# A message-passing layer in double blocks of 250 nodes, gathered from a table of linear maps of h

### Which function is being tuned?

```python
h = relu(layernorm(x))
xj0, xj1 = split(h[dst]); e0, e1 = edge_attr[:, 3:4], edge_attr[:, :3]
m0 = (xj0 * e0 @ wm000 + (xj1 . e1) @ wm110 / sqrt(3)) / sqrt(96)      # . sums over the 3 components
m1 = ((xj0 @ wm011) (x) e1 + (xj1 @ wm101) * e0) / sqrt(96)
msgs = merge(m0 + xj0 @ lm0 / 8, m1 + xj1 @ lm1 / sqrt(32))
a0, a1 = split(segment_sum(msgs, src, 3125))
u0 = (a0, h0 through wu000) + (a1 . h1 through wu110) / sqrt(3), scaled
u1 = (h0, a1 through wu011) + (h1, a0 through wu101), scaled
out = x + h + merge(u0 + h0 @ lu0 / 8, u1 + h1 @ lu1 / sqrt(32))
```

### What does the change do?

The table that is gathered holds, for each node, the sum part h@lm (160), the part B = h@(wm000, wm101) that the edge scalar multiplies (160), S = h0@wm011 (32) and the vectors of h (96): 448 numbers instead of 160. It is made in the first stage by TensorE, copied by ScalarE and stored; x + h + h@lu is made there too. In the second stage ScalarE scales B by the edge scalar, VectorE adds it, multiplies S and the edge vectors and adds those products too; TensorE sums 192 numbers an edge for two blocks of 125 nodes at once (250 columns of O). 26 lists instead of 27, 13 double blocks instead of 25 in the sorting, 217 steps instead of 237. In the third stage only the 32 vector products are still transposed and multiplied by weights; 16 rows of the sum over kinds go to GpSimd instead of 19.

```diff
+    NS = -(-NB // 2)
-    PP, T, W, SPLIT = 116, 16, 8, 2
+    PP, T, W, SPLIT = 121, 16, 8, 2
...
-    GH, GD, GR, GV = 0, D, 2 * D, 2 * D + 3 * M0
-    GW = GV + M1
+    ZB, ZS, ZH, TW = D, 2 * D, 2 * D + M1, 2 * D + M1 + V
+    ZW = TW + V
+    GW = D + M1
...
# first stage, sorting: every tile with NB columns has NS; G is [P, NS, 2 * GW]
-        OH = eb("block_one_hot", [PP, HT, NHL, NB])
+        OH = eb("block_one_hot", [PP, HT, NHL, NS])
...
+        def turned_after(i):
+            return [b for b in range(NB) if 4 + b * (NL - 6) // NB == i]
...
# first stage, ScalarE
+                def copy_turned(b):
+                    slot = b % 2
+                    act.wait_ge(s["h_turned"], b + 1)
+                    if b >= 2:
+                        act.wait_ge(s["tab_ready"], b - 1)
+                        act.wait_ge(h0T_stored[slot], 16 * (b // 2))
+                    act.activation(hT[:, slot, :], psH[0:M0, 0:B], ACT.Copy).then_inc(s["hT_copied"], 1)
+                    act.activation(h1T[:, slot, :], psH[0:V, 128:128 + B], ACT.Copy).then_inc(s["hT_copied"], 1)
+                def copy_table(b):
...
+                    act.activation(tab[:, slot, :], psTab[0:B, slot, 0:ZH], ACT.Copy).then_inc(s["tab_copied"], 1)
+                    act.activation(hx_sb[:, b, 0:M0], psTab[0:B, slot, ZH:ZH + M0], ACT.Copy).then_inc(s["x_added"], 1)
+                    act.activation(hx_sb[:, b, M0:D].rearrange("p (u k) -> p u k", k=3),
+                                   psTab[0:B, slot, ZH + M0:512].rearrange("p (k u) -> p u k", k=3), ACT.Copy
+                                   ).then_inc(s["x_added"], 1)
...
# first stage, TensorE
+                def turn_block(b):
...
+                    pe.transpose(psH[0:V, 128:128 + B], h_sb[:, b, M0:D], ident[0:B, 0:B])
+                    pe.transpose(psH[0:M0, 0:B], h_sb[:, b, 0:M0], ident[0:B, 0:B]).then_inc(s["h_turned"], 1)
+                def multiply_block(b):
+                    slot = b % 2
+                    pe.wait_ge(s["hT_copied"], 2 * b + 2)
...
+                    pe.matmul(to[:, 0:2 * D].rearrange("p (i f) -> p i f", i=2)[:, :, 0:M0], h0,
+                              U0[:, 0:2 * M0].rearrange("p (i f) -> p i f", i=2), start=True, stop=True)
+                    pe.matmul(to[:, 0:2 * D].rearrange("p (i f) -> p i f", i=2)[:, :, M0:D], h1,
+                              U1[:, 0:2 * V].rearrange("p (i f) -> p i f", i=2), start=True, stop=True)
+                    pe.matmul(to[:, 2 * D:ZH], h0, U0[:, 2 * M0:2 * M0 + M1], start=True, stop=True)
+                    pe.matmul(to[:, ZH:ZH + M0], h0, U0[:, 2 * M0 + M1:], start=True, stop=False)
+                    pe.matmul(to[:, ZH:ZH + M0], ident[0:B, 0:B], hx_sb[:, b, 0:M0], start=False, stop=True)
+                    pe.matmul(to[:, ZH + M0:512], h1, U1[:, 2 * V:], start=True, stop=False)
+                    pe.matmul(to[:, ZH + M0:512].rearrange("p (k u) -> p k u", k=3), ident[0:B, 0:B],
+                              hx_sb[:, b, M0:D].rearrange("p (u k) -> p k u", k=3), start=False, stop=True
+                              ).then_inc(s["tab_ready"], 1)
...
                 for i in range(NL):
                     sum_list(i)
                     if i > 0:
                         turn_list(i - 1)
+                    for b in turned_after(i):
+                        if b > 0:
+                            multiply_block(b - 1)
+                        turn_block(b)
                 turn_list(NL - 1)
+                multiply_block(NB - 1)
...
# second stage, GpSimd
-                            Z[:, slot, j, 0:D], None, h_dram,
+                            Z[:, slot, j, 0:TW], None, table,
...
# second stage, ScalarE: three products a tile become one
-                        act.activation(Z[:, slot, j, GD:GD + D], Z[:, slot, j, GH:GH + D], ACT.Copy,
-                                       scale=rec_all[:, t, 5:6]).then_inc(q["edge_products"], 1)
-                        for k in range(1, 3):
...
+                        act.activation(Z[:, slot, j, ZB:ZS], Z[:, slot, j, ZB:ZS], ACT.Copy,
+                                       scale=rec_all[:, t, 5:6]).then_inc(q["edge_products"], 1)
...
# second stage, TensorE
+                    for i in range(2):
+                        to = gp[0:B, slot % NPART, i * GW:(i + 1) * GW]
+                        for j in range(GT):
+                            of = O[:, slot, j, i * B:(i + 1) * B]
+                            last = pe.matmul(to, of, Z[:, slot, j, 0:GW], start=j == 0, stop=j == GT - 1)
...
# second stage, VectorE, products(g)
-                    dve.tensor_tensor(O[:, slot, :, :], nodes[:, None, :].broadcast_to([P, GT, B]),
-                                      c[:, :, 0:1].broadcast_to([P, GT, B]), ALU.is_equal).then_inc(q["products"], 1)
+                    for j in range(GT):
+                        dve.tensor_scalar(O[:, slot, j, :], nodes[:, :], rec_all[:, g * GT + j, 0:1], None, ALU.is_equal
+                                          ).then_inc(q["one_hots"], 1)
                     dve.wait_ge(gathered[slot], 16 * GT * (turn + 1))
...
-                    dve.tensor_tensor(zs[:, :, GR:GR + M0], zs[:, :, 0:M0], c[:, :, 2:3].broadcast_to([P, GT, M0]),
-                                      ALU.mult).then_inc(q["products"], 1)
+                    dve.tensor_tensor(rv[:, h, :, :, :], zs[:, :, ZH:TW].rearrange("p j (k u) -> p j k u", k=3),
+                                      vecs, ALU.mult).then_inc(q["rv_step"], 1)
+                    dve.tensor_tensor(zs[:, :, TW:ZW].rearrange("p j (k u) -> p j k u", k=3),
+                                      zs[:, :, None, ZS:ZH].broadcast_to([P, GT, 3, M1]), vecs, ALU.mult
+                                      ).then_inc(q["products"], 1)
+                    dve.wait_ge(q["edge_products"], GT * (g + 1))
+                    dve.tensor_tensor(zs[:, :, 0:D], zs[:, :, 0:D], zs[:, :, ZB:ZS], ALU.add).then_inc(q["products"], 1)
                     dve.wait_ge(q["rv_step"], g + 1)
+                    dve.wait_ge(q["products"], 4 * g + 2)
+                    dve.tensor_reduce(zs[:, :, D:GW], rv[:, h, :, :, :].rearrange("p j k u -> p j u k"), AX.X, ALU.add
+                                      ).then_inc(q["products"], 1)
+                    dve.tensor_tensor(zs[:, :, M0:D], zs[:, :, M0:D], zs[:, :, TW:ZW], ALU.add
                                       ).then_inc(q["products"], 1)
...
# third stage
-        WP = 19
+        WP = 16
...
-                        for c in range(4):
-                            pe.transpose(psA[:, 0, c * B:(c + 1) * B], Gs[:, slot, c * P:(c + 1) * P], idn)
-                        last = pe.transpose(psA[0:GREST, 1, 0:B], Gs[:, slot, 4 * P:GW], idn)
+                        last = pe.transpose(psA[0:M1, 1, 0:B], Gs[:, slot, D:GW], idn)
...
-                        for c in range(NCH):
-                            k = P if c < NCH - 1 else GREST
-                            last = pe.matmul(psA[0:B, 0, 0:D], GT_[0:k, slot, c, :], Wm[0:k, c, :],
-                                             start=c == 0, stop=c == NCH - 1)
+                        pe.matmul(psA[0:B, 0, 0:D], idn, Gs[:, slot, 0:D], start=True, stop=False)
+                        last = pe.matmul(psA[0:B, 0, 0:M0], vT[:, slot, :], W110[:, :], start=False, stop=True)
```

More of the change, by code:

```diff
@@ L42, in gnn_layer @@
     HALF_L = NLP // 2
-    LB = NLP * NB
-    assert HALF_L * NB <= 512
+    LB = NLP * NS
+    assert HALF_L * NS <= 512
     SHIFT = 512
@@ L104, in gnn_layer @@
             "lists_built", "combos_marked", "products_by_pool_built", "lists_summed", "sums_copied_out", "lists_turned", "lists_staged", "var_ready", "std_ready",
[L105 to L108, removed]
+            "norm_ready", "h_ready", "h_stored", "gblk_ready", "gblk_stored", "gblk_loaded", "ranked", "rows_spread",
+            "U_zeroed", "U_loaded", "U_scaled", "U_ready", "h_turned", "hT_copied", "tab_ready", "tab_copied", "x_added")}
         h0T_stored = [sem(f"h0T_stored{i}") for i in range(2)]
@@ L143, in gnn_layer @@
         winh = eb("winh", [PP, EC])
[L144 to L155, removed]
+        cw = eb("cw", [P, NLP, NS])
+        cwT = eb("cwT", [P, NS, NLP])
+        winend = eb("winend", [P, NLP, NS])
+        gi = eb("gi", [P, NS, NLP])
+        delta = eb("delta", [P, NLP, NS])
+        ws26 = eb("ws26", [P, NLP, NS + 1])
+        E26 = eb("E26", [P, NLP, NS + 1])
+        X2 = eb("X2", [PP, NL, 2, NS])
+        mask_lb = eb("mask_lb", [P, NLP, NS])
+        mask_bl = eb("mask_bl", [P, NS, NLP])
+        small = eb("small", [P, 10, NS])
+        gsm = eb("gsm", [P, NJ, NS + 2])
         gsm_i = eb("gsm_i", [P, NJ], i32)
@@ L158, in gnn_layer @@
         dest = eb("dest", [P, SPLIT, NLP], i32)
-        ZCOL = 948
-        assert DUMP * WREC % (P * ZCOL) == 0 and ZCOL % REC == 0 and ZCOL // REC + 23 * (P - 1) <= N
+        ZCOL, ZSTEP = 372, 24
+        assert DUMP * WREC % (P * ZCOL) == 0 and ZCOL % REC == 0 and ZCOL // REC + ZSTEP * (P - 1) <= N
```

(150 more changed lines are left out.)

202 lines of the change are left out of this document (71 added, 131 removed).

### Where does the old version spend its time?

How to read it: one execution, slowest core, us unless ns; L and a number is a source line. 1 busy time by engine, 2 the same in 40 slices (tenths; PEclk the granted TensorE clock), 3 DMA queues, 4 the chain that set the end, 5 groups by cost and what they waited for, 6 DMA issues and landing times. The chain is left out here.

```text
span 1234.5 us, 21911 instructions
## 1 busy us (share of the span) xinstructions
PE 1010.5 (82%) x6195; PEld 749.3 (61%) x6195; DVE 981.7 (80%) x1611; ACT 773.3 (63%) x2720; POOL 933.1 (76%) x744
## 2 busy tenths in 40 slices
PE   0157886388888888888888887979999999999998
PEld 0057886366565656666665665656666666666665
DVE  8999994777777777777777766766999999999997
ACT  1003410466667667777776675756888888888883
POOL 2025876777777777777777777748999999999996
PEclk9668888699999999999999999997999999999998
DMA  6000020952322222222222224213333333333330
GB/s 151 0 2 8 12 76 14 107 130 69 74 69 75 69 72 70 73 69 72 71 72 68 73 71 106 65 46 71 81 79 79 79 79 79 79 79 79 79 79 8
DMA packets 90231, 84.33 MB, mean 68 GB/s; under 512 B 54502, under 2 KB 78808, under 8 KB 90156
## 3 DMA queue, kind: packets, MB, share of 16 engines
q1 hardware_dynamic: 65676, 43.29, 16.8%
q0 software_dynamic: 24480, 40.19, 13.3%
HBM read 75.84 MB, written 7.58 MB: 68 GB/s over the span
## 5 line engine op out<-in xcount | busy, mean ns | idle before, releaser
L805 PE MATMUL G_part<-Z,O 128*125 128x272 f32 x1896 | 482.5, 405 | 123.5 <-DVE G L840 69.1
L694 POOL DMA_INDIRECT Z<-h_dram,idx x474 | 458.3, 967 | 145.2 <-issue 138.6
L805 PEld LDWEIGHTS G_part<-Z,O 128*125 128x125 f32 x1896 | 348.1, 191 | 243.8 <-DVE Z L832 159.8
L741 ACT ACTIVATE Z<-Z,rec_all 128x160 f32<-128x160 f32 x474 | 198.9, 420 | 184.1 <-DMA Z<-h_dram,idx 183.4
L745 ACT ACTIVATE Z<-Z,rec_all 128x64 f32<-128x64 f32 x948 | 270.8, 333 | 0.0
L971 ACT ACTIVATE pairs<-agg,hs 125x64 f32<-125x64 f32 x784 | 201.6, 336 | 0.0
L840 DVE TENSOR_TENSOR G<-G,G_part 125x544 f32 x237 | 168.7, 712 | 8.6 <-PE G_part L805 7.7
L826 DVE TENSOR_TENSOR rv<-Z,rec_all 128x192 f32<-128x192 f32 x237 | 84.8, 358 | 94.8 <-DMA Z<-h_dram,idx 94.3
L367 PE MATMUL list_sums<-work 116*96 116x128 f32 x864 | 111.4, 295 | 58.4 <-DVE work L514 51.6
L1140 POOL TENSOR_TENSOR q<-hs,agg 125x1024 f32<-125x1024 f32 x75 | 142.3, 1925 | 17.2 <-ACT agg L958 15.1
L823 DVE TENSOR_TENSOR O<-node_numbers,rec_all 128x250 f32<-128x250 f32 x237 | 98.4, 415 | 63.0 <-issue 55.7
(11 more groups left out here) (165 smaller groups left out, 1333.3 us busy)
## 6 DMA issues: line engine op xcount, KB each, us to landing
hb<-h0t_dram SPq DMA_DIRECT2D x50, 500.0 KB, 5.5
Z<-h_dram,idx POOLq DMA_INDIRECT x474
hx_sb<-in_x SPq DMA_DIRECT2D x1, 1750.0 KB
h_dram<-h_sb SPq DMA_DIRECT2D x1, 1750.0 KB
hblk<-h_dram SPq DMA_DIRECT2D x25, 70.0 KB
hs<-h_dram SPq DMA_DIRECT2D x25, 70.0 KB
out<-res SPq DMA_DIRECT2D x25, 70.0 KB
rec_dram<-zeros SPq DMA_DIRECT2D x1, 1422.0 KB, 10.7
```

The costliest lines, as they stand in the source:

```text
L694: pool.indirect_dma_start(Z[:, slot, j, 0:D], None, h_dram, bass.IndirectOffsetOnAxis(ap=idx[:, t:t + 1], axis=0)).then_inc(gathered[slot] ...
L741: act.activation(Z[:, slot, j, GD:GD + D], Z[:, slot, j, GH:GH + D], ACT.Copy, scale=rec_all[:, t, 5:6]).then_inc(q["edge_products"], 1)
L805: last = pe.matmul(gp[0:B, slot % NPART, i, 0:HALF], O[:, slot, j, :], Z[:, slot, j, i * HALF:(i + 1) * HALF], start=j == 0, stop=j == GT - 1)
```

### What were the times without the change?

| | us |
|---|---|
| time, median of 3 runs | 1236.65 (1236.1 to 1236.8) |
| the profiled execution's own time | 1236.59 |
| its span in the trace | 1234.5 |
| busy: PE, DVE, ACT, POOL | 1010.5, 981.7, 773.3, 933.1 |
| HBM read | 75.84 MB |

### Did it help?

Change in run time: +4.4%.

The changed kernel takes 1290.57 us (median of 4 runs, 1285.86 to 1296.03) against 1236.38 us before: the ratio is 1.0445, 95% interval 1.0401 to 1.049. It is slower by about 54 us.

What follows compares the result with a forecast made beforehand. Three stretches were summed apart: gathering bound by VectorE, lists by TensorE, the update by a loop of GpSimd's addition and VectorE's sums. 1236.7 - 18 + 20 - 25 gave about 1214 us, range 1165 to 1265.

Steps and rivals of the forecast that it cites:

- the right limit: Gathering: VectorE becomes the limit instead of GpSimd; lists: TensorE, already busy 111 us, gets more work, about 50 us.
- VectorE's step: Gathering: VectorE's instructions per step grow from about 1.8 to 2.7 us, so 217 steps take 586 us.
- 599 - 586: Gathering: 237 steps at GpSimd's 2.53 us before, against 217 at VectorE's 2.7 us after; called 15 to 20 us less.
- it entered 18: Gathering: the saving used in the sum for the whole kernel, 18 us off 1236.7.
- all such waits: Gathering: "a drain or two" in VectorE's step, listed with register loads of 0.2 us within the 2.7 us.
- The 25: Lists: VectorE's block operations halve, the longest from 11.4 to about 5.7 us, some 25 us in all ahead of the lists.
- the forecast's +20: Lists: 50 us more on TensorE, VectorE's 25 us less and a smaller clearing of G end the stretch some 20 us later.
- Forecast -25: Update: 16 rows instead of 19 save 0.9 us a block, about 23 us over 25, and 2 us at the start.
- a loop: Update: GpSimd's addition and VectorE's sums behind it form a loop of 15.4 us; fewer rows cut 4.05 to 3.4, 2.05 to 1.75.
- The way to the other side: Whole kernel: list round trips stall +50 us, VectorE's step 2.95 us (+41), update 25 off: about 1303 us; slower 0.32.

Runs made afterwards that it cites:

- with fixed places: Kernel before without VectorE's register loads, each step's sum going to a block fixed when the program is built: 1230.47 us against 1235.6 (ratio 0.9952).

### Why was the prediction wrong?

The forecast was 1214 us, faster with a chance of 0.64; the kernel took 1290.6, outside the range of 1165 to 1265. In gathering and in the lists it had named the right limit and priced it too low, both times towards faster; in the update its size was right.

**The main cause.** The kernel became slower because VectorE now sets the pace of gathering, at 2.95 us a step against GpSimd's 2.51 before, and because TensorE's products for the table set the pace of the lists. The first costs 37 us although there are 217 steps instead of 237, the second 39 us net of what the smaller sorting saves; the update gives 22 us back. With VectorE's register loads alone taken out the changed kernel took 1235.5 us, no longer slower than the kernel before; with its addition of B alone taken out it took 1219.0; with most of the table's products alone taken out, 1247.9. With the rows that are gathered cut from 1792 to 640 bytes it took 1290.9: the bytes are not the cause.

**Gathering: the terms of VectorE's step were too small.** The forecast put the step at 2.7 us, register loads and waits included, and so 586 us. Measured are 2.66 us without the loads and 2.95 with them: 0.25 x 217 = 54 us missed, most of the forecast's error of 77. (Its own figures give 599 - 586 = 13 us less than before; it entered 18.) Three terms carry it, by about 0.1 us each.
- The register loads. Every eighth step VectorE loads eight block numbers, the places of the next sums in G, into registers, and its other work pauses. The forecast took 0.2 us a step for this. A pause is 2.2 us on average, 0.27 us a step. In the kernel before, the same loads taken out gave 5 us, because VectorE had some 0.7 us a step to spare and caught up after each pause; in the changed kernel they gave 55. A cost that is hidden behind another engine becomes a cost in full the moment its own engine sets the pace.
- The comparisons for O. The forecast scaled a 700-element comparison of 524 ns down to 0.2 us for 250; start to start they take 0.26 us, two to a step.
- The wait on VectorE's own addition. The reduction writes over columns that the addition of 320 numbers reads, so it waits until that is done, and 0.58 us pass from the start of the one to the start of the other. The forecast had 0.4 for the addition and about 0.1 for all such waits. The Trainium skill (VectorE: DVE Perf Modes, section "The DRAIN you can't avoid") says, of a chain of copies with a semaphore after each or after the last alone, that the semaphore costs nothing extra. This trace differs for a wait on the operation just ahead: neighbours without one follow each other some 80 ns before the first one's recorded end, this pair 100 ns after it. No run took out the wait alone.

**Lists: TensorE's block was mis-sized.** The forecast took 25 us off for VectorE's operations ahead of the lists and added 50 for two transposes and seven products for each of 25 blocks. The 25 came in good part: the first list's product starts at 50.9 us instead of 71.2. But a block costs TensorE 2.6 us and not 2, so 65 us and not 50, since each of the seven f32 products with few columns takes 0.24 us or more from start to start, 2.3 us together. Another 11 us went where TensorE waits for ScalarE's copies of a transposed block: where two blocks follow one list, and once for 6 us, when the store of h stood in the queue ahead of the store that frees the buffer. After those 6 us TensorE was slower for a while: the next block and its list took 9.8 us instead of 6.2, in a stretch with a granted clock of 0.74 (204 to 224 us). One list fewer and shorter waits elsewhere give some 15 us back, so the forecast's +20 became +39. Products left out for 23 of 25 blocks gave 43 us back, with all those copies, stores and waits kept.

**Update: right in size, the mechanism shown in part.** Forecast -25, measured -22: the forecast said that GpSimd's addition and VectorE's sums behind it form a loop, which three rows fewer on GpSimd shorten. With 19 rows put back on GpSimd the kernel took 1316.4 us and the update its old 396 us, so that loop holds the update at its old pace even with TensorE's work some two microseconds a block shorter. But the forecast gave that shorter work no value, and this is not shown: in the kernel before TensorE was busy for 100 of 100 us there, and the three rows were never moved without it.

**The way to the other side** was named: a step of 2.95 us and lists 50 us longer, 1303 us in all. The step came as named. That the total comes near is in part luck: the lists were to stall on round trips between TensorE and ScalarE, and these took 11 us, while the products took the rest. All of "slower" had a chance of 0.32, although the step needed only terms somewhat larger than those rounded down.

### What carries over to other kernels?

When a change moves the limit to another engine, list all that this engine does in the step, the register loads and the waits on its own operations too: what was hidden in its idle time before is now paid in full, here 55 us instead of 5. Work that is taken off an engine counts only where that engine ends last: TensorE's lighter update alone gave nothing, and together with three rows moved inside the loop of the two other engines 22 us. And work moved to an earlier stage has to be costed against the engine that is busy there, by start-to-start times of its small products and not by their columns.

### What did the runs show of the hardware?

A gather instruction of 128 rows took GpSimd the same time for 1792 bytes a row as for 640 (means of 1023 and 1015 ns beside the same VectorE work): its cost did not hang on the bytes of a row.

In the changed kernel and its variants gathers took 1009 to 1020 ns on average over a run, against 956 and 967 in the two runs of the kernel before (with fixed places and without), and in the steady steps every second one took 1.10 us, as in the step shown in the result:

```profile
623.38 0.95 POOL L755 DMA_INDIRECT Z<-table,idx  x1 [0.30 <-issue]
624.64 1.11 POOL L755 DMA_INDIRECT Z<-table,idx  x1 [0.30 <-issue]
```

VectorE's scalar comparisons took 346 ns there, where the kernel before has 524 ns for 700 elements and 220 for 112, which puts 250 at about 0.29 us on a line. The Trainium skill (SBUF — State Buffer, section "Who interferes with whom") says that VectorE's `tensor_scalar` can take a pair of ports that GpSimd needs, and that one then blocks the other. The averages fit that, but the single gathers do not: above, the comparisons run from 623.38 to 623.98 us, beside the gather of 0.95, and the gather of 1.11 runs beside the addition of B, the reduction and the last sum. Without the register loads, the 202 gathers that overlap a comparison between 300 and 840 us have a median of 0.95 us, the 203 others one of 1.11. Which operation lengthens them stays open: a kernel with the comparison in its old form was not tried.

Eight register values cost VectorE 2.0 us (55 us over some 27 pauses) to 2.5 us (the longest pause), some 0.25 to 0.3 us each, and the wait was named after TensorE, which had long given what VectorE's next step needed.
